# Order of calls changed on ScalarE, VectorE and TensorE in the mixing and the tail of an image tower

**Trace summary.** One profiled execution on the slowest core, in us unless ns is written; L12 is line 12 of the kernel. 1 busy time (PEld: TensorE's weight loads), 2 busy tenths in 40 slices (PEclk: granted clock), 3 DMA queues, 4 the chain that ended last, 5 costly groups with the idle time before them and its releaser, 6 DMA issues.

```text
span 100.0 us, 2475 instructions; the slowest of 8 cores (98.0 to 100.0 us)
## 1 busy us (share of the span) xinstructions
PE 91.0 (91%) x945; PEld 85.2 (85%) x945; DVE 68.3 (68%) x221; ACT 47.9 (48%) x118; POOL 45.1 (45%) x54
## 2 busy tenths in 40 slices
PE   5979999299999999999999999999999999979930
PEld 5969999199999999988988989999999987957720
DVE  0066874798449985835286748999997983883870
ACT  0575462948448309494563312111189775873100
POOL 4000003296994987394059944689666410000000
PEclk9999999999999999999999999999999999999995
DMA  2989999999600000000000000000000000000384
GB/s 62 205 220 272 283 292 305 328 247 337 246 13 3 0 7 0 0 3 0 0 7 0 0 0 0 3 0 7 0 3 0 0 7 0 0 7 0 106 238 138
DMA packets 4955, 8.34 MB, mean 83 GB/s; under 512 B 480, under 2 KB 4064, under 8 KB 4944
## 3 DMA queue, kind: packets, MB, share of 16 engines
q1 hardware_dynamic: 4944, 8.20, 27.6%
HBM read 6.99 MB, written 1.20 MB: 82 GB/s over the span
## 4 chain that ended last, share of the span: by engine, by line
PE 68%; DMA 9%; SPq 6%; DVE 5%; ACT 5%; issue 1%; DVEq 0%; ACTq 0%
PE bank L1025 64%; DMA x_raw<-in_x 9%; SPq L346 4%; PE bank L1191 3%; DVE h L862 2%; DVE x_lo L685 1%; ACT L580 1%; SPq L353 1%; ACT x_hi L474 1%; DVE hid_blk L856 1%; ACT hid L569 1%; DVE spec_lo L729 1%; ACT xs_t L562 1%; DVE hid L850 1%; ACT spec_hi L498 0%
## 5 line engine op out<-in xcount | busy, mean ns | idle before, releaser
L1025 PE MATMUL bank<-w_tok_hi,x_hi 128*98 128x192 f32 x96 | 23.3, 258 | 2.6 <-DVE x_lo L685 1.8
L1025 PE MATMUL bank<-w_tok_lo,x_hi 128*98 128x192 f32 x96 | 22.7, 252 | 0.0
L1025 PE MATMUL bank<-w_tok_hi,x_lo 128*98 128x192 f32 x96 | 22.7, 252 | 0.0
L1025 PEld LDWEIGHTS bank<-w_tok_hi,x_hi 128*98 128x98 f32 x96 | 15.2, 163 | 3.5 <-DVE x_lo L685 2.0
L388 POOL TENSOR_TENSOR rstd<-var,neg_halves 98x2 f32<-98x2 f32 (+1 forms) x7 | 7.6, 1080 | 17.7 <-issue 13.6
L1025 PEld LDWEIGHTS bank<-w_tok_lo,x_hi 128*98 128x98 f32 x96 | 15.0, 163 | 0.0
L1025 PEld LDWEIGHTS bank<-w_tok_hi,x_lo 128*98 128x98 f32 x96 | 15.0, 163 | 0.0
L1025 PE MATMUL bank<-w_tok_hi 128*98 128x192 f32 x97 | 14.4, 273 | 0.0
L412 POOL TENSOR_TENSOR u_spec<-v_own,v_cross 98x384 f32<-98x384 f32 x8 | 8.2, 1025 | 8.4 <-DVE v_own L751 8.0
L1025 PE MATMUL bank<-w_p,mix 96*98 96x192 f32 (+1 forms) x64 | 11.9, 327 | 0.0
L1025 PEld LDWEIGHTS bank<-w_tok_hi 128*98 128x98 f32 x97 | 10.9, 164 | 1.0 <-issue 0.9
(11 more groups left out here) (113 smaller groups left out, 203.4 us busy)
## 6 DMA issues: line engine op xcount, KB each, us to landing
x_raw<-in_x SPq DMA_DIRECT2D x5, 588.0 KB, 11.0
x_raw<-in_x SPq DMA_DIRECT2D x9, 196.0 KB, 6.1
out<-h SPq DMA_DIRECT2D x8, 147.0 KB
w_tok<-in_w_tok SPq DMA_DIRECT2D x3, 192.0 KB, 4.3
pack<-in_pack SPq DMA_DIRECT2D x1, 514.0 KB, 11.8
pack<-in_pack SPq DMA_DIRECT2D x1, 428.8 KB, 13.0
w_p<-in_w_p SPq DMA_DIRECT2D x1, 192.0 KB, 11.1
pack<-in_pack SPq DMA_DIRECT2D x1, 162.0 KB, 9.3
```

What stands on the lines that cost most here:

```text
L1025: return nc.tensor.matmul(dst, lhsT, rhs, start=start, stop=stop)
```

**Timings so far.**

| | before |
|---|---|
| median of 3 executions | 101.41 us (100.94 to 101.6) |
| the profiled execution's own time | 101.76 us |
| its span on the slowest core (core 1) | 100.0 us |
| spans of all cores | 98.0 to 100.0 us |
| busy share of TensorE / VectorE / ScalarE / GpSimd | 91% / 68% / 48% / 45% |
| chain that ended last, by engine | TensorE 68%, DMA 9%, SyncE's queue 6%, VectorE 5%, ScalarE 5% |
| unread TensorE products of 128x192 (line 1025, w_tok_hi alone) | 97 |

**Computes.**

```python
def reference(x, W, b, W_A, W_V, W_proj, b_proj, slot_params, scale, W_down, b_down, W_up, b_up):
    h = patches(x) @ W + b                                   # 196 tokens x 192 for each image
    xl = layernorm(h)
    z_star = softmax(xl @ W_A, over tokens)                  # 12 heads
    V = xl @ W_V
    # each head: circular correlation over the tokens of z_star / N with V
    h = h + mixed(z_star, V) @ W_proj + b_proj
    Xn = l2_normalize(layernorm(h))
    logits = Xn @ l2_normalize(slot_params) * scale          # 196 tokens x 32 slots
    D = softmax(logits, over tokens)
    C = softmax(logits, over slots)
    X_tilde = D.T @ Xn                                       # slots x 192
    H = gelu(X_tilde @ W_down + b_down)                      # 8 experts, 4 slots each
    Y = C @ (H @ W_up + b_up)
    return h + Y
```

**Patch.** The same calls stand in another order in three of the engine programs, and the unread products are dealt out otherwise (98 instead of 97 counted calls of keep_warm). GpSimd's and SyncE's lists and all functions stay as they are. In the lists below a call stands for a function printed above.

```diff
@@ -636,8 +636,8 @@
             values_out(7)
             mixed_sine(0)
             heads_exp(1)
+            soft_out(1)
             mixed_sine(1)
-            soft_out(1)
             coefs(1)
             mixed_sine(2)
             mixed_sine(3)
@@ -648,32 +648,32 @@
             unit(0)
             unit(1)
             unit(2)
-            unit(3)
             turned_units(0)
             turned_units(1)
+            unit(3)
             turned_units(2)
+            unit(4)
             turned_units(3)
-            unit(4)
             logits_out(0)
             turned_units(4)
             turned_units(5)
             dispatch_exp(0)
+            dispatch_out(0)
             turned_units(6)
             turned_units(7)
-            dispatch_out(0)
+            combine_exp(0)
             logits_out(1)
             dispatch_exp(1)
-            combine_exp(0)
+            combine_exp(1)
             dispatch_out(1)
             slots_out(0)
-            combine_exp(1)
             load_table(ACT.Gelu, 1)
+            gelu(0)
             slots_out(1)
-            gelu(0)
             combine_out(0)
+            combine_out(1)
+            gelu(1)
             y_out(0)
-            gelu(1)
-            combine_out(1)
             y_out(1)
 
         @block.vector
@@ -952,62 +952,62 @@
             spectra_low(7)
             own_products(1)
             own_products(2)
+            head_max(1)
             mixed_sums(0)
-            head_max(1)
             head_norm(1)
             own_products(3)
             mixed_sums(1)
             residual(0)
             stats2(0)
             own_products(4)
-            mixed_sums(2)
             residual(1)
             stats2(1)
+            mixed_sums(2)
+            moments2(0)
             own_products(5)
             mixed_sums(3)
             residual(2)
-            moments2(0)
             own_products(6)
+            own_products(7)
             mixed_sums(4)
-            own_products(7)
             residual(3)
             stats2(2)
+            stats2(3)
             mixed_sums(5)
-            stats2(3)
             residual(4)
             stats2(4)
+            moments2(1)
             mixed_sums(6)
-            moments2(1)
             residual(5)
             unit_scale(0)
             stats2(5)
             mixed_sums(7)
+            unit_scale(1)
             moments2(2)
             residual(6)
-            unit_scale(1)
             stats2(6)
+            unit_scale(2)
             moments2(3)
+            residual(7)
             moments2(4)
-            residual(7)
-            unit_scale(2)
             stats2(7)
+            moments2(5)
             unit_scale(3)
             unit_scale(4)
-            moments2(5)
             unit(5)
+            slot_max(0)
+            unit_scale(5)
             unit(6)
-            unit_scale(5)
-            slot_max(0)
             unit(7)
             combine_sub(0)
             slot_recip(0)
+            combine_norm(0)
             slot_max(1)
             slots_normed(0)
             combine_sub(1)
             slot_recip(1)
-            combine_norm(0)
+            combine_norm(1)
             slots_normed(1)
-            combine_norm(1)
             hidden_blocks(0)
             hidden_blocks(1)
             output(0)
@@ -1321,74 +1321,72 @@
             values(6)
             values(7)
             inverse(0)
-            keep_warm(2, before_combine=True)
+            keep_warm(1, before_combine=True)
             head_tokens(1)
-            keep_warm(7, before_combine=True)
+            keep_warm(10, before_combine=True)
             inverse(1)
+            turn_soft(1)
             project(0)
-            turn_soft(1)
-            keep_warm(6, before_combine=True)
             head_coefs(1)
+            project(1)
             inverse(2)
-            project(1)
-            keep_warm(4, before_combine=True)
+            keep_warm(15, before_combine=True)
             inverse(3)
             project(2)
-            keep_warm(3, before_combine=True)
             inverse(4)
-            keep_warm(5, before_combine=True)
             project(3)
+            keep_warm(2, before_combine=True)
             inverse(5)
+            project(4)
             keep_warm(1, before_combine=True)
-            project(4)
-            keep_warm(2, before_combine=True)
             inverse(6)
             project(5)
             keep_warm(4, before_combine=True)
             inverse(7)
             project(6)
+            keep_warm(1, before_combine=True)
+            turn_units(0)
+            keep_warm(5, before_combine=True)
+            turn_units(1)
+            keep_warm(2, before_combine=True)
+            project(7)
+            turn_units(2)
+            keep_warm(2, before_combine=True)
+            turn_units(3)
+            keep_warm(9, before_combine=True)
+            turn_units(4)
+            logits(0)
+            keep_warm(7, before_combine=True)
+            turn_units(5)
+            turn_logits(0)
             keep_warm(8, before_combine=True)
-            turn_units(0)
-            keep_warm(3, before_combine=True)
-            turn_units(1)
-            project(7)
-            keep_warm(13, before_combine=True)
-            turn_units(2)
+            turn_dispatch(0)
+            turn_units(6)
+            turn_units(7)
             keep_warm(1, before_combine=True)
-            turn_units(3)
-            keep_warm(11, before_combine=True)
-            logits(0)
-            keep_warm(1, before_combine=True)
-            turn_units(4)
-            turn_units(5)
-            keep_warm(3, before_combine=True)
-            turn_logits(0)
-            turn_units(6)
-            keep_warm(1, before_combine=True)
-            turn_units(7)
-            turn_dispatch(0)
+            slot_inputs(0)
+            logits(1)
             keep_warm(5, before_combine=True)
-            logits(1)
-            slot_inputs(0)
-            keep_warm(1, before_combine=True)
             turn_logits(1)
-            keep_warm(6, before_combine=True)
+            keep_warm(7, before_combine=True)
             turn_dispatch(1)
             turn_slots(0)
-            keep_warm(3, before_combine=True)
+            turn_combine(0)
+            keep_warm(5, before_combine=True)
             slot_inputs(1)
             expert_down(0)
+            keep_warm(2, before_combine=True)
             turn_slots(1)
-            turn_combine(0)
             turn_combine(1)
-            keep_warm(1, before_combine=True)
+            keep_warm(4, before_combine=True)
             expert_down(1)
+            keep_warm(2, before_combine=True)
             expert_up(0)
-            keep_warm(6, before_combine=True)
+            keep_warm(5, before_combine=True)
             combine(0)
             combine(1)
+            expert_up(1)
             combine(2)
-            expert_up(1)
             combine(3)
             combine(4)
             combine(5)
```

**Forecast.** Dependences between engines and what their lists hold up were taken to set the end; early logits and second gelu against later copies, first gelu and y gave a likeliest gain of about 0.1 us: 101.3 us, between 100.3 and 102.3.

**Effect.** The kernel now needs 1.1% more time.

The changed kernel takes 102.75 us (median of 4 executions, 102.52 to 102.9), against 101.35 us for the kernel before (4 executions, 100.94 to 101.6). The ratio is 1.0112 with a 95% interval of 1.0068 to 1.0156: slower by about 1%, above the range of the prediction.

A forecast was written before the change was run, and what follows sets the result against it.

The forecast's parts named there:

- last unit of the second group (end): VectorE, slot maximum now ahead of the last units: the unit of image 7 was to stay near 81.21 us.
- first gelu: ScalarE, behind the second dispatch copy and table load: forecast to start about 0.3 us later.
- first y: First result y, behind the delayed copies, table load and first gelu: forecast about 0.5 us later.
- end of the last output: Eight outputs of 0.49 us each from about 92.5 us, ending 0.2 us earlier to 0.2 us later than before.
- each inverse stays within half a microsecond: Mixing: second norm comes forward, while each inverse and projection stays within half a microsecond of its old place.
- The lead of 0.9 us at the first logits: First logits, at 79.59 us before, should start about 0.9 us earlier; the lead does not reach the second group.
- the slip of the second logits: TensorE: inputs of the first slots go ahead of the second logits, at 83.30 us before, which slip about 0.3 us.
- The combine exponential ahead of the second dispatch copy: ScalarE: the 0.42 us exponential delays the copy, at 86.13 us before, and the copies, table load and first gelu behind it.
- the strongest way to a loss: Copy behind the combine exponential holds slot inputs, table load and both gelus a full microsecond, giving 102.3 us.
- hardly a gap: Final stretch: the eight outputs, 0.49 us each, run from about 92.5 us almost without a break.
- The gain at the second gelu: Second gelu, at 91.26 us before, no longer waits for the first group's y and comes about 0.8 us earlier.

**Why the prediction was wrong.**

It forecast next to no change (101.3 us, 100.3 to 102.3) and the kernel became 1.1% slower. Point by point, in us behind the first inverse, so that the loading phase is left out:

| | forecast difference | measured |
|---|---|---|
| inverses of the mixing | within 0.5 | second +0.35, third +1.21, fourth +0.93, fifth +0.71, sixth +0.66, seventh and last +0.49 |
| first logits | -0.9 | -0.15 |
| last unit of the second group (end) | 0 | +0.70 |
| second logits | +0.3 | +1.00 |
| first gelu | +0.3 | +0.69 |
| first y | +0.5 | +0.75 |
| second gelu | -0.8 | -0.44 |
| end of the last output | -0.2 to +0.2 | +0.89 |

**The main cause.** The loss has two halves of nearly the same size, and they add up: with only the mixing in the new order the last output ended 0.50 us later than before, with only the tail in the new order 0.40 us later, with both 0.89 us later. In both, a call that the chain waited for had been put behind calls that were not needed so soon: in the mixing it begins with the third inverse, put behind the second projection, and in the tail it is the units, the logits and the dispatch softmax of the second group, put behind work of the first group. Each half was won back in a run of its own (the end 0.62 and 0.42 us earlier); both in one kernel was not run.

**The step that failed first: "each inverse stays within half a microsecond".** TensorE now makes the second projection before the third inverse, and VectorE makes residual(1) and stats2(1) before the sums of image 2. TensorE before the change (head coefficients, third inverse, second projection, fourth inverse):

```profile
58.59 1.16 PE L1025 MATMUL bank<-z_t,pack 98*98 98x48 f32 x12
59.58 0.89 PE L1025 MATMUL bank<-pack,u_spec 98*96 98x98 f32 x8
60.30 1.47 PE L1025 MATMUL bank<-w_p,mix 96*98 96x192 f32 x8
...
61.97 0.84 PE L1025 MATMUL bank<-pack,u_spec 98*96 98x98 f32 x8
```

and after it (head coefficients, second projection, third inverse, 15 unread products, fourth inverse):

```profile
58.49 1.16 PE L1025 MATMUL bank<-z_t,pack 98*98 98x48 f32 x12
59.49 1.51 PE L1025 MATMUL bank<-w_p,mix 96*98 96x192 f32 x8
60.84 0.84 PE L1025 MATMUL bank<-pack,u_spec 98*96 98x98 f32 x8
61.46 1.56 PE L1025 MATMUL bank<-w_tok_hi 128*98 128x192 f32 x15
62.93 0.89 PE L1025 MATMUL bank<-pack,u_spec 98*96 98x98 f32 x8
```

VectorE after it, from the own products of image 4 to the sums of image 2:

```profile
60.59 0.55 DVE L751 TENSOR_TENSOR v_own<-v_spec,coef 98x384 f32<-98x384 f32 x1
61.06 0.55 DVE L765 TENSOR_TENSOR h<-bank,h 98x384 f32<-98x384 f32 x1
61.64 0.62 DVE L771 BATCH_NORM_STATS2 st<-h 98x6 f32<-98x192 f32 x2
62.18 0.34 DVE L760 TENSOR_TENSOR mix<-bank,sine 96x196 f32<-96x196 f32 x1
62.44 0.35 DVE L761 TENSOR_TENSOR mix<-bank,sine 96x196 f32<-96x196 f32 x1
```

The third inverse moves from 59.58 to 60.84 us, behind the second projection, though the sums that free its bank ended at 58.33 us (VectorE, 57.98 for 0.35). The fourth moves from 61.97 to 62.93. It needs the sums of image 2, since both use one bank, and these need a sine that ScalarE makes from the third inverse. ScalarE after the change:

```profile
61.72 0.32 ACT L525 COPY sine<-bank 96x196 f32<-96x196 f32 x1 [1.64 <-PE bank L1025]
```

The sine ends at 62.04 us and the sums start at 62.18. So the residual and the statistics ahead of them fill a wait and cost 0.14 us at most; it is the third inverse that is late. The sums end at 62.79 us, 0.14 us before the fourth inverse, which also has 15 unread products ahead of it; what these add within the 0.14 us was not separated. With the third inverse put ahead of the second projection again (with the sums of image 2 ahead of the residual, and 4 unread products for 15) the third inverse came 1.36 us and the fourth 1.06 us earlier. The delay does not stay local: no later inverse can start before the sums of the image before, so the chain inherits it, and 0.49 us are left at the last inverse.

The later calls of VectorE (own_products(7), stats2(3) and moments2(1) ahead of the sums of the next image) are the other part, and they can only be judged together with the start, the edit just told:

| end of the last output (tail new in all) | later VectorE calls new | later VectorE calls old |
|---|---|---|
| start of the mixing new | 44.45 | 44.93 |
| third image first, as before | 45.19 | 43.83 |

Undoing one part alone made the kernel 0.48 or 0.74 us later still, undoing both made it 0.62 us earlier, which is more than the 0.50 us that the mixing had cost. With the early start and the new later calls, moments2(0) stood ahead of the sums of image 3, and the fifth inverse came at 11.51 us against 10.87 with both undone; then own_products(7) waited on VectorE for a buffer that GpSimd still read (two products of 0.55 us took 1.84 us) and held up the sums of image 4, and the sixth inverse came at 14.27 us against 13.08. With the late start and the old later calls, moments2(0) came so late that GpSimd started its roots 0.76 us later, and the seventh inverse waited for the GpSimd sum behind them, 16.93 us against 16.45. No single call carries the loss of the mixing.

**The lead of 0.9 us at the first logits was 0.15 us.** That lead was forecast for a mixing in its old place. With the mixing old and the tail new the first logits did come 0.63 us earlier (25.76 against 26.39), so the tail's order gives that lead and the late mixing eats 0.48 us of it; the other 0.27 us of the forecast did not come even so.

**The second group: right mechanism, wrong size.** The prediction named slot_max(0) ahead of unit(6) and slot_inputs(0) ahead of logits(1), and put the slip of the second logits at 0.3 us; it was 1.0 us. VectorE after the change:

```profile
79.77 0.65 DVE L802 TENSOR_SCALAR xn<-h,mv,scale 98x192 f32<-98x192 f32 x2
80.85 0.36 DVE L809 TENSOR_REDUCE d_m<-lg 128x1 f32<-128x196 f32 x1 [0.43 <-ACT lg L536]
81.12 0.15 DVE L790 SCALAR_TENSOR_TENSOR norm<-root 98x2 f32<-98x2 f32 x1
...
81.39 1.23 DVE L802 TENSOR_SCALAR xn<-h,mv,scale 98x192 f32<-98x192 f32 x4
```

VectorE is free at 80.42 us, but slot_max(0), next in its list, waits 0.43 us for the first logits, and the last two units start only at 81.39; TensorE turns them at 82.82, behind turn_dispatch(0), and ScalarE copies them at 83.36, behind dispatch_out(0). Earlier first logits do not remove this wait: with only the tail in the new order they came 0.48 us earlier than here, and slot_max(0) waited just as long, since VectorE came to it earlier too. VectorE in that run:

```profile
80.70 0.36 DVE L809 TENSOR_REDUCE d_m<-lg 128x1 f32<-128x196 f32 x1 [0.43 <-ACT lg L536]
```

There the second logits were 0.52 us late (30.61 against 30.09). So of the 1.00 us the tail's own order makes 0.52, against 0.3 forecast, and the late mixing 0.48.

From there the slip goes on to the table load (+0.99) and the first gelu (+0.69; slots_out(1) no longer stands between the load and it). But the second logits alone are not the handle. Putting the units of the second group first moved the second logits 0.64 us earlier and the end only 0.11 us: the combine softmax of the first group stood ahead on VectorE, and 5 and 7 unread products on TensorE. Clearing these too moved the table load 0.62 us earlier and the end still only 0.10 us, since slots_normed(1) and six unread products held expert_up(0). Only with the whole way open, slots_normed(1) ahead of combine_norm(1) and one unread product where six had been, did the end come 0.42 us earlier, the loss of the tail half. What the new places and the fewer unread products each gave in this last step was not separated.

**The combine exponential ahead of the second dispatch copy** was priced as a delay of the copy and of all behind it, the first gelu 0.3 us later. The copy is delayed, the load and the gelu behind it are not: with the combine softmax put back to its old places on the three engines and nothing else undone, the copy came 0.37 us earlier (33.87 against 34.24), but the table load stayed (34.85 against 34.88), since the exponential then stood between the copies and the load. The first y came 0.60 us later, as the second combine turn then blocked TensorE's list. The full microsecond that the prediction named as the strongest way to a loss did appear at the table load (+0.99), but by the second logits and not by the exponential.

**The last outputs.** The forecast did not add up: the first output stood at 92.43 us before, so with the first y 0.5 us later it belongs at 92.93 and not at 92.5; eight outputs of 0.49 us end at 96.85 us from there, but at 96.42 from 92.5, which is 0.35 us before the old end of 96.77 and outside the forecast of 0.2 either way. And "hardly a gap" was wrong. Only two outputs run before the gap, which is 0.66 us long; the other six start at 94.83 us and take 2.88 us, where before five started at 94.34 and took 2.43. From the start of the first y to the end it is 5.86 us after and 5.72 us before, so this costs 0.14 us and the later y the other 0.75. The gain at the second gelu (0.44 instead of 0.8 us) bought nothing: the second y waits for expert_up(1), and that stands behind combine(0) and combine(1), which need the late first y.

TensorE's granted clock was 1.00 from 53 to 95 us in the kernel before, after, and in the runs with 11 and 10 unread products fewer, so the clock has no part in this.

**What to carry to other kernels.**

In programs with one fixed list for each engine, ask of every moved call what its engine will sit and wait for there, and who waits for the calls behind it; a recurrence (here one bank for the inverses of all images) passes the first such delay on to the end. Lists, buffers and blocks of filler are fitted to each other: undo one part alone and it may get worse though the part is at fault, so test halves that can be shown to add up, and then the parts in pairs. Count marks from the point where the change begins, on all cores: here that showed 0.1 us, where the loading phase moves the whole by 1 us and more.

**What the hardware showed beside.**

A small VectorE instruction of moments2, 0.17 us long elsewhere, took 0.56 us in the changed kernel while a GpSimd product ran. VectorE and GpSimd after the change:

```profile
63.11 0.56 DVE L783 TENSOR_SCALAR root_in<-mv 98x4 f32<-98x4 f32 x1
```

```profile
62.80 0.84 POOL L407 TENSOR_TENSOR v_cross<-v_spec,coef 98x384 f32<-98x384 f32 x1
```

It ends at 63.67 us, 0.03 us after the product (62.80 + 0.84 = 63.64). With the third inverse put back ahead of the second projection the same instruction took 0.84 us (70.99) and ended 0.04 us after a GpSimd sum that ended at 71.79. The Trainium skill, "SBUF — State Buffer", section "Who interferes with whom", says that GpSimd and a VectorE instruction in a two-port mode exclude each other for a whole instruction, the second one waiting for the first. By that rule the instruction would end right behind the product, and in these two cases the trace agrees, with 0.03 and 0.04 us; whether it ran in such a mode no run here shows. It does not go for every pair: in the changed kernel the same operation on half the elements (98x2, 79.09 us) took 0.17 us in the middle of a GpSimd root that ran from 78.33 to 79.37 us. What the 0.39 us cost is open: without them VectorE would have reached the sums of image 3 earlier, but the sine that these need ended at 64.18 us, and they started at 64.21.

The first output of a series starts 0.92 us behind the start of its combine (92.23 to 93.15 and 93.91 to 94.83 us in the changed kernel), though four combines pass through TensorE in 1.45 us. So each break in the series of combines shows up as a gap in the outputs; what makes the 0.92 us was not tried.
